# A four-layer graph network on one Trainium2 core: in its last layer, a scan over nodes, the r gate from two half products and the far product in two pieces

## Chip, cores and metric

The kernel runs on 1 core of one Trainium2 chip, in float32 throughout. The metric is the device time of one execution in microseconds (us); the median of several runs is quoted.

## What is computed

64 graphs of 128 nodes with 128 features pass four layers, each followed by a residual and a layer norm. The change lies in the last one, a scan over the nodes in order. Cut to it, the reference is:

```python
d = jnp.sum(adj, axis=-1)
dinv = jnp.where(d != 0, 1.0 / jnp.where(d != 0, d, 1.0), 0.0)
norm_adjT = jnp.swapaxes(adj, 1, 2) * dinv[:, :, None]
def step(h, i):
    x = jnp.take(h_e, i, axis=1)
    row = jnp.take(norm_adjT, i, axis=1)
    x_par = jnp.einsum('bj,bjd->bd', row, h)
    iou = x @ W_ioux.T + b_ioux + x_par @ W_iouh.T + b_iouh
    r, z = jnp.split(iou, 2, axis=1)
    r, z = (jax.nn.sigmoid(r), jax.nn.sigmoid(z))
    hc = jnp.tanh(x @ W_coux.T + b_coux + x_par * r @ W_couh.T + b_couh)
    h_new = z * x_par + (1.0 - z) * hc
    return jax.lax.dynamic_update_slice(h, h_new[:, None, :], (0, i, 0)), None
h_out, _ = jax.lax.scan(step, h_e, jnp.arange(n))
```

Node n+1 needs the new h of node n wherever an edge joins them, so the 128 steps are a chain.

## The kernel before

Three layers run first, as matmuls over pairs of graph tiles and over small joint groups, and then `gated_scan` (L1524). A tile in the scan holds the 128 features on the partitions and the 64 graphs along the row, so one node is 128x64, and a "row" below is the 64 columns of one node.

The 128 nodes go in 4 spans of 32, a span in 4 blocks of 8 (`S`). Ahead of a span matmuls build `sums`, what each of its nodes receives from nodes outside the span. Within the span, node n gives to later nodes in three ways. The next node n+1 gets its share at once. The nodes n+2 up to at most three nodes into the next block get theirs from the far product, `far` = `coefs` times h (L1786): 9 rows for the first node of a block down to 2 for its last, and 6 down to none in the last block of a span. Nodes beyond get theirs through the block's transposed h and the `spread` matmuls, which a correction (L1833, five steps of a span) adds to `sums`.

`x_par` of the next node is made in two parts, so that little is left to do once the tanh is there:

- x(n+1) = early + late; early = sums[n+1] + coef·z·x(n) and late = coef·(1−z)·hc.

Order is set by hand: each engine has its own loop over spans and nodes, its queue runs in the order of the code, and semaphores tie the queues. Step n of each:

- VectorE (`after_tanh` of the node before, L1764 to L1789, then L1813 to L1845): late (L1770), fresh = (1−z)·hc (L1771), x (L1775), h = fresh + z·x (L1780), the whole far product (L1786), xr = x·r (L1817), the z products of x and of coef·x (L1821), a correction if due (L1833), early (L1837), near_z = coef·(1−z) (L1838).
- GpSimd: coef·x (L1728), then the first row of the far product into `sums[n+1]` (L1737), then its other rows (L1744), then, in 12 steps of a span, half of a `step_mat` build (L1711), and in the last block of the first three spans a cut of the next span's edges (L150). Early waits for L1737 (`near_added`).
- TensorE: four r matmuls on x, four z matmuls on x (all L1889, from `gate`), the spreads and gates of x that are due, four candidate matmuls on xr (L1889), and a filler against the identity (`keep_busy`, L1916), whose width `free_columns` sets so that a step streams 640 columns.
- ScalarE: sigmoid of r (L1692), sigmoid of z (L1695), tanh (L1698), and once a block the copies of the transposed h (L1679).
- SyncE: stores rows of h and loads the coefficients of the block after the next once a block's far products are made.

`late` and `near_z` stand in PSUM beside the z products, `early`, x and `far` in SBUF. `sums` and h are parts of the buffer that the trace calls hn.

Of the kernel before, what the change touches and what calls it, by code (L numbers as in the profile page):

```python
# [19 lines left out]
P = 128  # L20
B = 64
# [1502 lines left out]
def gated_scan(nc, dram, X, adj, keep, space, x_fm, consts, ahead, near_coefs, x_kept, kept, out):  # L1524

    with ExitStack() as ctx:
# [28 lines left out]
        early = sb("early", [P, B])  # L1555
        far = sb("far", [P, 2, REACH - 1, B])
# [12 lines left out]
        z_near_x, zx, late, near_z = own(0), own(1), own(2), own(3)  # L1569
# [20 lines left out]
        far_ready, near_added, far_added = sem("far_ready"), sem("near_added"), sem("far_added")  # L1590
# [33 lines left out]
        def _(sp):  # L1624
# [21 lines left out]
            for span in range(P // SPAN):  # L1646
                for p in range(BLOCKS):
                    block = span * BLOCKS + p

                    sp.wait_ge(h_nm_ready, 2 * (block + 1))  # L1650
                    sp.wait_ge(base_done, (span + 1) * NG)
                    sp.dma_start(by_node(X[block * S:(block + 1) * S]),
                                 h_nm[:, p].rearrange("p g d -> p (g d)")).then_inc(rows_in, 16)
                    if p == 0 and span + 1 < P // SPAN:
                        sp.wait_ge(sums_ready, span + 1)
                        load_inverse(sp, dram, inverse_fm, span + 1, inverse_in)
                    if p == BLOCKS - 1:

                        sp.wait_ge(rows_in, 16 * (block + 2))
                    if block + 2 < P // S:  # L1660

                        sp.wait_ge(far_ready, span * FAR_NODES + min(S * (p + 1), FAR_NODES))
                        load_coefs(sp, near_coefs, coefs, block + 2, coefs_in)
                sp.wait_ge(normed, span + 1)
                store(span)
                if span + 1 < P // SPAN:
                    load_kept(span + 1)

        @block_of_engines.scalar
        def _(act):  # L1670
# [11 lines left out]
            for span in range(0, P // SPAN):  # L1682
# [5 lines left out]
                for n in range(SPAN):  # L1688
                    p, s = divmod(n, S)
                    turn = span * SPAN + n + 1  # L1690
                    act.wait_ge(r_done, turn)
                    nc.scalar.activation(gate_column(R, n), gate_column(R, n), ACT.Sigmoid,  # L1692
                                         bias=bias[:, 0:1]).then_inc(r_ready, 1)
                    act.wait_ge(z_done, turn)
                    nc.scalar.activation(gate_column(Z, n), gate_column(Z, n), ACT.Sigmoid,  # L1695
                                         bias=bias[:, 1:2]).then_inc(z_ready, 1)
                    act.wait_ge(c_done, turn)
                    nc.scalar.activation(hc[:, n % 2], ps[:, C, n % 2 * B:(n % 2 + 1) * B], ACT.Tanh,  # L1698
                                         bias=bias[:, 2:3]).then_inc(hc_ready, 1)
                    if s == 0 and p:  # L1700
                        lay_rows(span * BLOCKS + p - 1, p - 1)
# [3 lines left out]
        def _(pool):  # L1705
# [13 lines left out]
            for span in range(0, P // SPAN):  # L1719
                for n in range(SPAN):  # L1720
                    p, s = divmod(n, S)
                    turn = span * SPAN + n + 1
                    if n + 1 < SPAN:
                        if s == 0:
# [4 lines left out]
                                                ALU.mult).then_inc(near_x_ready, 1)  # L1729
                    if n and FARS[n - 1] > 0:  # L1730
# [5 lines left out]
                        pool.wait_ge(far_ready, span * FAR_NODES + n)  # L1736
                        nc.gpsimd.tensor_tensor(sums[:, n + 1], sums[:, n + 1], far[:, (n - 1) % 2, 0], ALU.add).then_inc(near_added, 1)  # L1737
                    if n and FARS[n - 1] > 1:

                        rows, count = slice(n + 2, n + 1 + FARS[n - 1]), FARS[n - 1]  # L1740
                        if (p, s) in CORRECTIONS:
                            alone(pool, consts["identity_in"])
                            pool.wait_ge(corr_added, corrections_before(span, p, s) + 1)
                        nc.gpsimd.tensor_tensor(sums[:, rows], sums[:, rows], far[:, (n - 1) % 2, 1:count], ALU.add).then_inc(far_added, 1)  # L1744
# [15 lines left out]
        def _(dve):  # L1760
            nc.vector.tensor_tensor(bias[:], bias_x[:], bias_h[:], ALU.add).then_inc(bias_ready, 1)

            def after_tanh(span, n):
# [4 lines left out]
                if n + 1 < SPAN:  # L1768
                    dve.wait_ge(near_z_ready, step)
                    nc.vector.tensor_tensor(late, near_z, hc[:, n % 2], ALU.mult).then_inc(late_ready, 1)  # L1770
                nc.vector.scalar_tensor_tensor(out=fresh[:], in0=gate_column(Z, n), scalar=1.0, in1=hc[:, n % 2],  # L1771
                                               op0=ALU.subtract, op1=ALU.mult, reverse0=True).then_inc(fresh_ready, 1)
                if n + 1 < SPAN:
                    dve.wait_ge(late_ready, step)
                    nc.vector.tensor_tensor(x_par(n + 1), early[:], late, ALU.add).then_inc(x_ready, 1)  # L1775
# [5 lines left out]
                if FARS[n] > 0:  # L1781
                    if n > 1:

                        dve.wait_ge(far_added, span * REST_NODES + n - 1)
                    dve.wait_ge(h_ready, turn)
                    nc.vector.tensor_tensor(far[:, n % 2, 0:FARS[n]], coef(n, 1, FARS[n]),  # L1786
                                            h_new[:, p % 2, s].unsqueeze(1).broadcast_to([P, FARS[n], B]),
                                            ALU.mult).then_inc(far_ready, 1)

            dve.sem_inc(added, 1)  # L1790
            for span in range(0, P // SPAN):
# [16 lines left out]
                for n in range(SPAN):  # L1808
# [10 lines left out]
                    if n + 1 < SPAN:  # L1819
# [6 lines left out]
                        if (p, s) in CORRECTIONS:  # L1826
# [13 lines left out]
                                                       reverse0=True).then_inc(near_z_ready, 1)  # L1840
                        dve.wait_ge(early_ready, step)
# [28 lines left out]
        def _(pe):  # L1870
# [48 lines left out]
            def free_columns(n):  # L1919

                p, s = divmod(n, S)
                columns = 3 * B + (P if n and s % 2 == 0 else 0) + (P if p and s == 0 else 0)
# [12 lines left out]
            for span in range(0, P // SPAN):  # L1935
# [32 lines left out]
                for n in range(SPAN):  # L1968
# [3 lines left out]
                    pe.wait_ge(x_ready, turn)  # L1972
                    gate(0, R[p % 2], column, x_par(n)).then_inc(r_done, 1)
                    if n:
                        pe.wait_ge(fresh_ready, turn - 1)
                    gate(1, Z[p % 2], column, x_par(n)).then_inc(z_done, 1)
# [187 lines left out]
```

## Time and profile before

| | |
|---|---|
| runs | 1162.51 us median of 3 (1157.18 to 1176.58) |
| the profiled execution | 1156.73 us, of which the profiled span is 1154.9 us |
| busy in the span | PE 967.5 us (84%), DVE 860.3 (74%), POOL 546.0 (47%), ACT 483.3 (42%) |
| mean granted TensorE clock | 0.942 |

PE is TensorE, DVE VectorE, POOL GpSimd, ACT ScalarE. The span runs from the first to the last instruction; 1.8 us of the execution lie around it. A busy share is an average over four layers with different limits, so for a change in the scan only the scan's stretch, about 755 to 1155 us, says something, and there the single step.

### The profile page before, as it was taken

How to read it: one execution, taken by the hardware profiler on the slowest of the kernel's cores; microseconds unless marked ns; L12 is line 12 of the kernel's file. 1: busy time of each engine (PE TensorE's matmuls, PEld its weight loads, DVE VectorE, ACT ScalarE, POOL GpSimd, SP SyncE). 2: the span in 40 equal slices, each digit the busy share in tenths (PEclk: the TensorE clock that was granted, in tenths of full speed). 3: DMA queues.
4: the chain of work that ended last, by engine and by line, in shares of the span. 5: the costliest groups of instructions: out<-in, count | busy, mean ns of one | idle time of the engine just before them, and what ended most of it. 6: DMA issues, size and time to landing. Idle time of an engine off the chain costs nothing. (4 is left out here: it accounts for less than half of the span.)

```text
span 1154.9 us, 22478 instructions
## 1 busy us (share of the span) xinstructions
PE 967.5 (84%) x7517; PEld 632.6 (55%) x7517; DVE 860.3 (74%) x2855; ACT 483.3 (42%) x1130; POOL 546.0 (47%) x809
## 2 busy tenths in 40 slices
PE   8999999999999999995958982577777767776873
PEld 4565656555566565653747862455444544544551
DVE  3567777877677787777356999578878887878886
ACT  3444444444444444443316767633313322331331
POOL 2233534334343444433016756646736655664662
PEclk9999999999999999997989995589979999999997
DMA  5012110202011110200003004505444352734331
GB/s 166 3 40 61 40 38 20 75 10 74 20 40 48 38 41 17 60 15 8 16 20 61 3 14 163 214 2 130 115 142 107 70 124 90 155 89 142 70 79 47
DMA packets 74533, 77.07 MB, mean 67 GB/s; under 512 B 30705, under 2 KB 52529, under 8 KB 73905
## 3 DMA queue, kind: packets, MB, share of 16 engines
q1 hardware_dynamic: 73553, 75.14, 24.3%
q8 instruction: 59, 0.97, 0.4%
q14 instruction: 57, 0.47, 0.2%
q10 hardware_dynamic: 864, 0.49, 0.2%
HBM read 60.03 MB, written 11.38 MB: 62 GB/s over the span
## 5 line engine op out<-in xcount | busy, mean ns | idle before, releaser
L456 POOL TENSOR_TENSOR zh<-z,h 128x512 f32<-128x512 f32 x64 | 96.7, 1511 | 218.2 <-ACT z L391 218.2
L595 DVE TENSOR_TENSOR n<-n,z 128x512 f32<-128x512 f32 x80 | 71.7, 897 | 51.5 <-ACT n L401 51.2
L585 DVE SCALAR_TENSOR_TENSOR n_pre<-ps,b_hh,r 128x512 f32<-128x512 f32 x80 | 59.6, 745 | 65.4 <-ACT r L389 65.4
L389 ACT ACTIVATE r<-ps,b_rz 128x512 f32<-128x512 f32 x80 | 55.0, 687 | 118.5 <-PE ps L731 118.4
L1692 ACT ACTIVATE ps<-ps,bias 128x64 f32<-128x64 f32 x128 | 37.2, 290 | 146.4 <-PE ps L1889 146.4
L1744 POOL TENSOR_TENSOR hn<-hn,far 128x256 f32<-128x256 f32 (+7 forms) x116 | 87.8, 757 | 12.5 <-DVE hn L1833 12.5
L391 ACT ACTIVATE z<-ps,b_rz 128x512 f32<-128x512 f32 x80 | 55.0, 687 | 82.3 <-PE ps L735 82.3
L1889 PE MATMUL ps<-x_near,wh 128*32 128x64 f32 x2048 | 56.4, 229 | 36.3 <-DVE x_near L1775 31.7
L731 PE MATMUL ps<-agg_sb,w_both 128*128 128x512 f32 x160 | 83.0, 600 | 0.0
L686 PEld LDWEIGHTS ps<-h,w_hh 128*128 128x128 f32 x256 | 48.6, 190 | 61.2 <-issue 61.2
L735 PE MATMUL ps<-agg_sb,w_both 128*128 128x512 f32 x160 | 81.7, 592 | 0.0
L733 PE MATMUL ps<-agg_sb,w_both 128*128 128x512 f32 x160 | 81.7, 592 | 0.0
L1889 PEld LDWEIGHTS ps<-x_near,wh 128*32 128x32 f32 x2048 | 35.3, 111 | 79.9 <-DVE x_near L1775 76.1
L1728 POOL TENSOR_TENSOR x_near<-x_near,coefs 128x64 f32<-128x64 f32 x124 | 45.0, 363 | 69.0 <-DVE x_near L1775 37.4
L1786 DVE TENSOR_TENSOR far<-coefs,hn 128x576 f32<-128x576 f32 (+6 forms) x120 | 67.4, 561 | 13.3 <-DVE hn L1780 1.8
L387 ACT COPY agg_sb<-ps 128x512 f32<-128x512 f32 x80 | 46.9, 586 | 71.5 <-PE ps L719 71.5
L686 PE MATMUL ps<-h,w_hh 128*128 128x256 f32 x256 | 76.1, 379 | 0.0
L1916 PE MATMUL ps<-x_fm,identity 128*128 128x64 f32 (+3 forms) x232 | 75.1, 406 | 0.0
L1889 PE MATMUL ps<-xr,wh 128*32 128x64 f32 x1024 | 41.5, 234 | 39.4 <-DVE xr L1817 33.7
L1698 ACT ACTIVATE hc<-ps,bias 128x64 f32<-128x64 f32 x128 | 40.1, 313 | 72.4 <-PE ps L1889 72.4
L719 PEld LDWEIGHTS ps<-edges,h_rows 128*128 128x128 f32 x512 | 66.7, 191 | 3.8
L719 PE MATMUL ps<-edges,h_rows 128*128 128x128 f32 x512 | 67.5, 275 | 0.0
(223 smaller groups left out, 2415.3 us busy)
## 6 DMA issues: line engine op xcount, KB each, us to landing
coefs<-near_coefs SPq DMA_DIRECT2D x16, 320.0 KB, 6.8
coefs<-near_coefs SPq DMA_DIRECT2D x16, 288.0 KB, 7.1
h_in<-in_x_fm SPq DMA_DIRECT2D x16, 256.0 KB, 3.8
x_rows<-in_x_nm SPq DMA_DIRECT2D x16, 256.0 KB, 3.9
adj<-in_adj_nm SPq DMA_DIRECT2D x16, 256.0 KB, 3.0
X<-in_x_nm SPq DMA_DIRECT2D x8, 512.0 KB, 4.1
inverse_fm<-inverse_by_node SPq DMA_DIRECT2D x4, 1024.0 KB, 9.2
coefs<-near_coefs SPq DMA_DIRECT2D x16, 256.0 KB, 7.1
```

Of the source, the lines that this page charges most:

```text
L456: nc.gpsimd.tensor_tensor(zh[:, s, :], z[:, s, :], src[:, s, :], ALU.mult).then_inc(zh_ready, 1)
L585: nc.vector.scalar_tensor_tensor(out=n_pre[:, s, :], in0=ps[:, HN[s], :], scalar=b_hh[:, 2:3], in1=r[:, s, :], op0=ALU.add, op1=ALU.mult). ...
L595: nc.vector.tensor_tensor(n[:, s, :], n[:, s, :], z1[:, s, :], ALU.mult).then_inc(n_scaled, 1)
L686: nc.tensor.matmul(ps[:, HN[s], cols], w_hh[:, 2, :], state[:, s, cols], start=True, stop=True)
L719: one = nc.tensor.matmul(ps[:, SHARED[1 - s], g * P:(g + 1) * P], rows[:, s, g * P:(g + 1) * P], edges[:, s, g * P:(g + 1) * P], start=Tru ...
L731: nc.tensor.matmul(ps[:, R[s], :], w_both[:, layer, 0, :], agg_sb[:, s, :], start=False, stop=True).then_inc(r_done, 1)
L733: nc.tensor.matmul(ps[:, SHARED[s], :], w_both[:, layer, 2, :], agg_sb[:, s, :], start=True, stop=True).then_inc(n_done, 1)
L735: nc.tensor.matmul(ps[:, Z[s], :], w_both[:, layer, 1, :], agg_sb[:, s, :], start=False, stop=True).then_inc(z_done, 1)
L1744: nc.gpsimd.tensor_tensor(sums[:, rows], sums[:, rows], far[:, (n - 1) % 2, 1:count], ALU.add).then_inc(far_added, 1)
L1786: nc.vector.tensor_tensor(far[:, n % 2, 0:FARS[n]], coef(n, 1, FARS[n]), h_new[:, p % 2, s].unsqueeze(1).broadcast_to([P, FARS[n], B]), AL ...
L1889: one = nc.tensor.matmul(ps[rows, bank, column], wh[:, which, rows], moving, start=False, stop=True, skip_group_check=True)
L1916: nc.tensor.matmul(ps[:, TURN, 0:nodes * B], identity[:], x_fm[:, 0:nodes, :], start=True, stop=True, skip_group_check=True)
```

## The change

Five edits, all in `gated_scan`:

1. TensorE makes the r gate of a node (but the first of a span) from four matmuls on early and four on late, which accumulate; the z gate still takes x. `late` moves from PSUM to SBUF for it.
2. ScalarE copies early into PSUM (`early_again`) behind the tanh, and x is added from late and that copy; the addition waits for the copy.
3. VectorE makes only the first row of the far product behind h; the other rows come from `spread_far`, one step later, between near_z and late.
4. GpSimd adds those other rows of node n−2 in step n, behind coef·x and ahead of the first row of node n−1.
5. The filler is 64 columns narrower; two waits of SyncE and those of the far product follow the new semaphores.

```diff
-        z_near_x, zx, late, near_z = own(0), own(1), own(2), own(3)
+        z_near_x, zx, near_z = own(0), own(1), own(2)
+        early_again = ps[:, C, 2 * B:3 * B]
...
                     nc.scalar.activation(hc[:, n % 2], ps[:, C, n % 2 * B:(n % 2 + 1) * B], ACT.Tanh,
                                          bias=bias[:, 2:3]).then_inc(hc_ready, 1)
+                    if n + 1 < SPAN:
+                        act.wait_ge(early_ready, span * NEAR + n + 1)
+                        nc.scalar.copy(early_again, early[:]).then_inc(early_copied, 1)
...
+                    if n > 1 and FARS[n - 2] > 1:
+
+                        rows, count = slice(n + 1, n + FARS[n - 2]), FARS[n - 2]
+                        if divmod(n - 1, S) in CORRECTIONS:
+                            alone(pool, consts["identity_in"])
+                            pool.wait_ge(corr_added, corrections_before(span, *divmod(n - 1, S)) + 1)
+                        alone(pool, consts["identity_in"])
+                        pool.wait_ge(far_ready, span * REST_NODES + n - 1)
+                        nc.gpsimd.tensor_tensor(sums[:, rows], sums[:, rows], far[:, n % 2, 1:count], ALU.add).then_inc(far_added, 1)
                     if n and FARS[n - 1] > 0:
 
                         if n > 1:
                             alone(pool, consts["identity_in"])
                             pool.wait_ge(far_added, span * REST_NODES + min(n - 1, REST_NODES))
                         alone(pool, consts["identity_in"])
-                        pool.wait_ge(far_ready, span * FAR_NODES + n)
+                        pool.wait_ge(first_ready, span * FAR_NODES + n)
                         nc.gpsimd.tensor_tensor(sums[:, n + 1], sums[:, n + 1], far[:, (n - 1) % 2, 0], ALU.add).then_inc(near_added, 1)
-                    if n and FARS[n - 1] > 1:
-
-                        rows, count = slice(n + 2, n + 1 + FARS[n - 1]), FARS[n - 1]
...
-                        nc.gpsimd.tensor_tensor(sums[:, rows], sums[:, rows], far[:, (n - 1) % 2, 1:count], ALU.add).then_inc(far_added, 1)
...
                 if n + 1 < SPAN:
                     dve.wait_ge(late_ready, step)
-                    nc.vector.tensor_tensor(x_par(n + 1), early[:], late, ALU.add).then_inc(x_ready, 1)
+                    dve.wait_ge(early_copied, step)
+                    nc.vector.tensor_tensor(x_par(n + 1), late[:], early_again, ALU.add).then_inc(x_ready, 1)
...
-                        dve.wait_ge(far_added, span * REST_NODES + n - 1)
+                        dve.wait_ge(far_added, span * REST_NODES + min(n - 1, REST_NODES))
+                        dve.wait_ge(near_added, span * FAR_NODES + n - 1)
                     dve.wait_ge(h_ready, turn)
-                    nc.vector.tensor_tensor(far[:, n % 2, 0:FARS[n]], coef(n, 1, FARS[n]),
-                                            h_new[:, p % 2, s].unsqueeze(1).broadcast_to([P, FARS[n], B]),
-                                            ALU.mult).then_inc(far_ready, 1)
+                    nc.vector.tensor_tensor(far[:, n % 2, 0], coef(n, 1, 1).squeeze(1), h_new[:, p % 2, s],
+                                            ALU.mult).then_inc(first_ready, 1)
+
+            def spread_far(span, n):
+
+                p, s = divmod(n, S)
+                nc.vector.tensor_tensor(far[:, n % 2, 1:FARS[n]], coef(n, 2, FARS[n] - 1),
+                                        h_new[:, p % 2, s].unsqueeze(1).broadcast_to([P, FARS[n] - 1, B]),
+                                        ALU.mult).then_inc(far_ready, 1)
...
+                        if n and FARS[n - 1] > 1:
+                            dve.wait_ge(h_ready, turn - 1)
+                            spread_far(span, n - 1)
                         dve.wait_ge(early_ready, step)
...
-                columns = 3 * B + (P if n and s % 2 == 0 else 0) + (P if p and s == 0 else 0)
+                columns = 4 * B + (P if n and s % 2 == 0 else 0) + (P if p and s == 0 else 0)
...
-                    pe.wait_ge(x_ready, turn)
-                    gate(0, R[p % 2], column, x_par(n)).then_inc(r_done, 1)
                     if n:
+                        pe.wait_ge(early_ready, span * NEAR + n)
+                        gate(0, R[p % 2], column, early[:])
+                        pe.wait_ge(late_ready, span * NEAR + n)
+                        gate(0, R[p % 2], column, late[:]).then_inc(r_done, 1)
+                        pe.wait_ge(x_ready, turn)
                         pe.wait_ge(fresh_ready, turn - 1)
+                    else:
+                        pe.wait_ge(x_ready, turn)
+                        gate(0, R[p % 2], column, x_par(n)).then_inc(r_done, 1)
                     gate(1, Z[p % 2], column, x_par(n)).then_inc(z_done, 1)
```

On GpSimd, steps 2 and 3 of the first span stood like this before (hn is `sums`, step_mat the builds):

```order
L1728 TENSOR_TENSOR x_near<-x_near,coefs 128x64 [waits x_par_ready,identity_in]
L1737 TENSOR_TENSOR hn<-hn,far 128x64 [waits identity_in,far_ready,far_added]
L1744 TENSOR_TENSOR hn<-hn,far 128x448
L1711 TENSOR_TENSOR step_mat<-between,same_graph 128x256 [waits pair_done,identity_in]
L1728 TENSOR_TENSOR x_near<-x_near,coefs 128x64 [waits x_par_ready,identity_in]
L1737 TENSOR_TENSOR hn<-hn,far 128x64 [waits identity_in,far_ready,far_added]
L1744 TENSOR_TENSOR hn<-hn,far 128x384
```

and stand like this now:

```order
L1735 TENSOR_TENSOR x_near<-x_near,coefs 128x64 [waits x_par_ready,identity_in]
L1745 TENSOR_TENSOR hn<-hn,far 128x512 [waits far_ready,identity_in]
L1753 TENSOR_TENSOR hn<-hn,far 128x64 [waits identity_in,first_ready,far_added]
L1718 TENSOR_TENSOR step_mat<-between,same_graph 128x256 [waits pair_done,identity_in]
L1735 TENSOR_TENSOR x_near<-x_near,coefs 128x64 [waits x_par_ready,identity_in]
L1745 TENSOR_TENSOR hn<-hn,far 128x448 [waits far_ready,identity_in]
L1753 TENSOR_TENSOR hn<-hn,far 128x64 [waits identity_in,first_ready,far_added]
```

The wide addition has gone from behind the one-row addition to between it and coef·x; the wide one belongs to the node before the one of the one-row addition, so it is a row wider.

On VectorE, from one early to the next in a block, before:

```order
L1837 TENSOR_TENSOR early<-hn,ps 128x64 [waits zx_ready,near_added]
L1838 SCALAR_TENSOR_TENSOR ps<-ps,coefs 128x64
L1770 TENSOR_TENSOR ps<-ps,hc 128x64 [waits near_z_ready,hc_ready,early_ready]
L1771 SCALAR_TENSOR_TENSOR fresh<-ps,hc 128x64
L1775 TENSOR_TENSOR x_near<-early,ps 128x64 [waits late_ready]
L1780 TENSOR_TENSOR hn<-fresh,ps 128x64 [waits fresh_ready,zx_ready]
L1786 TENSOR_TENSOR far<-coefs,hn 128x384 [waits h3_ready,far_added]
L1817 TENSOR_TENSOR xr<-x_near,ps 128x64 [waits x_par_ready,r3_ready]
```

and now:

```order
L1854 TENSOR_TENSOR early<-hn,ps 128x64 [waits zx_ready,near_added]
L1855 SCALAR_TENSOR_TENSOR ps<-ps,coefs 128x64
L1803 TENSOR_TENSOR far<-coefs,hn 128x384 [waits h3_ready]
L1779 TENSOR_TENSOR late<-ps,hc 128x64 [waits near_z_ready,hc_ready,early_ready]
L1780 SCALAR_TENSOR_TENSOR fresh<-ps,hc 128x64
L1785 TENSOR_TENSOR x_near<-late,ps 128x64 [waits early_copied,late_ready]
L1790 TENSOR_TENSOR hn<-fresh,ps 128x64 [waits fresh_ready,zx_ready]
L1797 TENSOR_TENSOR far<-coefs,hn 128x64 [waits h3_ready,near_added,far_added]
L1834 TENSOR_TENSOR xr<-x_near,ps 128x64 [waits x_par_ready,r3_ready]
```

The far product has become a one-row product in its old place (L1797) and a wide one ahead of late (L1803).

## Rows read from the trace of the kernel before

**Rows 1.** Sums: length; busy of PE, PEld, DVE, ACT, POOL; clock; DMA share, GB/s.

```profile
755.00:1155.00 400.00, 288.29 (x4362) 190.96 (x4360) 320.37 (x1381) 116.97 (x423) 232.80 (x464) 0.94 0.39 98
760.00:765.00 5.00, 4.73 (x40) 2.71 (x41) 3.47 (x17) 1.20 (x5) 3.71 (x6) 0.50 0.02 5
```

**Rows 2.** Line L1817 (xr) per span: count, ns min/median/max, first to last start.

```profile
L1817 DVE TENSOR_TENSOR xr<-x_near,ps x32: 206/220/222, 757.5 to 837.2; 128x64 f32<-128x64 f32 x32
...
L1817 DVE TENSOR_TENSOR xr<-x_near,ps x32: 206/220/222, 857.4 to 937.7; 128x64 f32<-128x64 f32 x32
...
L1817 DVE TENSOR_TENSOR xr<-x_near,ps x32: 206/220/223, 957.6 to 1036.5; 128x64 f32<-128x64 f32 x32
...
L1817 DVE TENSOR_TENSOR xr<-x_near,ps x32: 206/220/222, 1056.4 to 1135.4; 128x64 f32<-128x64 f32 x32
```

**Rows 3.** Timeline of VectorE and GpSimd over one wide step: start, length, engine, line.

```profile
1006.02 0.32 POOL L1728 TENSOR_TENSOR x_near<-x_near,coefs 128x64 f32<-128x64 f32 x1
1006.11 0.71 DVE L1786 TENSOR_TENSOR far<-coefs,hn 128x448 f32<-128x448 f32 x1
...
1006.74 0.21 DVE L1817 TENSOR_TENSOR xr<-x_near,ps 128x64 f32<-128x64 f32 x1
...
1006.99 0.32 POOL L1737 TENSOR_TENSOR hn<-hn,far 128x64 f32<-128x64 f32 x1 [0.65 <-DVE far L1786]
...
1007.26 1.00 POOL L1744 TENSOR_TENSOR hn<-hn,far 128x384 f32<-128x384 f32 x1
1007.34 0.22 DVE L1837 TENSOR_TENSOR early<-hn,ps 128x64 f32<-128x64 f32 x1 [0.19 <-POOL hn L1737]
...
1007.48 0.23 DVE L1838 SCALAR_TENSOR_TENSOR ps<-ps,coefs 128x64 f32<-128x64 f32 x1
...
1007.84 0.23 DVE L1770 TENSOR_TENSOR ps<-ps,hc 128x64 f32<-128x64 f32 x1
...
1008.11 0.22 DVE L1775 TENSOR_TENSOR x_near<-early,ps 128x64 f32<-128x64 f32 x1
1008.22 0.72 POOL L1711 TENSOR_TENSOR step_mat<-between,same_graph 128x256 f32<-128x256 f32 x1
...
1008.71 0.65 DVE L1786 TENSOR_TENSOR far<-coefs,hn 128x384 f32<-128x384 f32 x1
...
1008.91 0.63 POOL L1728 TENSOR_TENSOR x_near<-x_near,coefs 128x64 f32<-128x64 f32 x1
```

**Rows 4.** Timeline of a narrow step, the chain through PE and ACT included.

```profile
992.66 0.22 DVE L1775 TENSOR_TENSOR x_near<-early,ps 128x64 f32<-128x64 f32 x1
...
992.93 0.43 PE L1889 MATMUL ps<-x_near,wh 128*32 128x64 f32 x16 [0.46 <-DVE x_near L1775]
993.02 0.32 POOL L1728 TENSOR_TENSOR x_near<-x_near,coefs 128x64 f32<-128x64 f32 x1 [0.64 <-DVE x_near L1775]
993.17 0.45 DVE L1786 TENSOR_TENSOR far<-coefs,hn 128x256 f32<-128x256 f32 x1
...
993.32 0.29 ACT L1692 ACTIVATE ps<-ps,bias 128x64 f32<-128x64 f32 x1 [1.20 <-PE ps L1889]
...
993.64 0.22 DVE L1817 TENSOR_TENSOR xr<-x_near,ps 128x64 f32<-128x64 f32 x1
...
994.24 0.22 DVE L1837 TENSOR_TENSOR early<-hn,ps 128x64 f32<-128x64 f32 x1
994.30 0.31 ACT L1698 ACTIVATE hc<-ps,bias 128x64 f32<-128x64 f32 x1 [0.49 <-PE ps L1889]
...
994.74 0.23 DVE L1770 TENSOR_TENSOR ps<-ps,hc 128x64 f32<-128x64 f32 x1
```

**Rows 5.** Groups by shape, scan only: busy us, mean ns of one, idle before.

```profile
L1744 POOL TENSOR_TENSOR hn<-hn,far 128x512 f32<-128x512 f32 x12 | 15.2, 1266 | 0.0
...
L1744 POOL TENSOR_TENSOR hn<-hn,far 128x64 f32<-128x64 f32 x16 | 5.1, 319 | 0.0
...
L1833 DVE TENSOR_TENSOR hn<-hn,ps 128x320 f32<-128x320 f32 x12 | 5.8, 487 | 1.7 <-POOL hn L1737 1.7
```

More of the change, by code:

```diff
@@ L1555, in gated_scan @@
         early = sb("early", [P, B])
+        late = sb("late", [P, B])
         far = sb("far", [P, 2, REACH - 1, B])
@@ L1589, in gated_scan @@
         fresh_ready = sem("fresh_ready")
-        far_ready, near_added, far_added = sem("far_ready"), sem("near_added"), sem("far_added")
+        early_copied = sem("early_copied")
+        first_ready, far_ready, near_added, far_added = sem("first_ready"), sem("far_ready"), sem("near_added"), sem("far_added")
         h_ready = sem("h3_ready")
@@ L1660, in _ @@
                     if block + 2 < P // S:
-                        sp.wait_ge(far_ready, span * FAR_NODES + min(S * (p + 1), FAR_NODES))
+                        sp.wait_ge(first_ready, span * FAR_NODES + min(S * (p + 1), FAR_NODES))
+                        sp.wait_ge(far_ready, span * REST_NODES + min(S * (p + 1), REST_NODES))
                         load_coefs(sp, near_coefs, coefs, block + 2, coefs_in)
@@ L1735, in _ @@
                         alone(pool, consts["identity_in"])
-                        pool.wait_ge(far_ready, span * FAR_NODES + n)
+                        pool.wait_ge(first_ready, span * FAR_NODES + n)
                         nc.gpsimd.tensor_tensor(sums[:, n + 1], sums[:, n + 1], far[:, (n - 1) % 2, 0], ALU.add).then_inc(near_added, 1)
-                    if n and FARS[n - 1] > 1:
-                        rows, count = slice(n + 2, n + 1 + FARS[n - 1]), FARS[n - 1]
-                        if (p, s) in CORRECTIONS:
-                            alone(pool, consts["identity_in"])
-                            pool.wait_ge(corr_added, corrections_before(span, p, s) + 1)
-                        nc.gpsimd.tensor_tensor(sums[:, rows], sums[:, rows], far[:, (n - 1) % 2, 1:count], ALU.add).then_inc(far_added, 1)
                     if n in builds:
@@ L1769, in after_tanh @@
                     dve.wait_ge(near_z_ready, step)
-                    nc.vector.tensor_tensor(late, near_z, hc[:, n % 2], ALU.mult).then_inc(late_ready, 1)
+                    nc.vector.tensor_tensor(late[:], near_z, hc[:, n % 2], ALU.mult).then_inc(late_ready, 1)
                 nc.vector.scalar_tensor_tensor(out=fresh[:], in0=gate_column(Z, n), scalar=1.0, in1=hc[:, n % 2],
```

## The prediction

> **What bounds the kernel now.** I read the sums by stretch first, then the spacing of one line per span, then the timeline of single steps. The scan's stretch is 400 us of the span, and no engine fills it: VectorE is busy for 320 us, TensorE for 288, GpSimd for 233 [rows 1]. So a chain sets the time. From the first xr to the last of a span lie 31 steps; the four spans take 79.7, 80.3, 78.9 and 79.0 us, together 317.9, or 2.56 a step [rows 2].
>
> A narrow step shows the chain at its shortest [rows 4]: from x to the r matmuls 0.27, to the sigmoid 0.39, to xr 0.32, to the tanh 0.66, to late 0.44, and from late to x 0.27 [rows 3]: 2.35 us. In a wide step VectorE is in the way: the far product of 448 columns holds it from 1006.11 to xr at 1006.74, GpSimd adds its first row at 1006.99, early starts at 1007.34, late at 1007.84 [rows 3]. The other rows are added from 1007.26 to 1008.26, while late, x and h are made, and nobody waits for them. That is what the reader is to see: GpSimd's wide addition is hidden, as it stands behind the addition that early needs.
>
> Two more things stand in these rows. GpSimd's records are real time: the build at 1008.22 starts where the 1.00 us addition ends. And a far product, with both inputs in SBUF, and a GpSimd instruction shut each other out. The product asked for at 1008.71 stands while the build runs to 1008.94 and ends 0.42 later, at 1009.36; coef·x, asked for at 1008.91, after it, ends only at 1009.54, though it needs 0.32 alone. The one of 448 columns ends 0.48 after coef·x does (1006.34). So a product ends 0.015 + 0.067 us per row of 64 columns after it gets its turn, and turns go in the order of asking.
>
> The Trainium skill states the same in "SBUF — State Buffer", section "Who interferes with whom": a Vector instruction with two SBUF inputs and a GpSimd instruction that reads SBUF exclude each other, and whichever issues first holds the shared port for its whole length. The trace agrees (0.42 and 0.48 us after the other's end). By that rule the new one-row product must ask before a GpSimd addition of up to 1.27 us does, or wait for all of it; that is a rival below.
>
> **The change part by part.** I count a step from late to late.
>
> r gate: it no longer waits for x, so the 0.27 from late to x leaves this chain: 0.27 + 0.39 + 0.32 + 0.66 + 0.44 = 2.08. The four matmuls on early run behind the filler while VectorE still works; the filler loses 64 columns for the 64 that they add, so TensorE's load stays.
>
> x waits for one more semaphore. With one it starts 0.04 after late ends (1008.07), late with three 0.13 after near_z ends (1007.71) [rows 3]. So the price lies between 0 and 0.09; I take 0.06. The copy of early on ScalarE is about as long as a sigmoid (0.29 [rows 4]); taking 0.14 for each release, it ends 0.65 after early starts and reaches VectorE at 0.78. By the sum below x stands 0.62 + 0.067 a row behind early, so the copy is late only where the wide product has one or two rows, by 0.09 and 0.02: under 2 us over the scan, not counted. Elsewhere the wide product covers it.
>
> One-row product: asked for 0.51 after x, as far is now [rows 4], it waits for coef·x (0.36 + 0.32 after x) and ends 0.08 later; xr can start 0.08 before that end, as behind far [rows 3], at 0.68 behind x. The r chain brings it at 0.98 behind late, nearly the same. I price it at nothing.
>
> What is late next is on GpSimd. The wide addition of node n−2 now stands between coef·x of step n and the one-row addition that early(n) waits for, and the wide product of n−1 stands between near_z and late. Both are in the ring:
>
> - late to x 0.27 + 0.06; x to coef·x 0.36 [rows 4]; coef·x to the wide addition 0.28, as two neighbours follow on GpSimd (1006.99 to 1007.26);
> - the wide addition A, 0.32 for one row, 1.27 for eight [rows 5], 0.135 a row;
> - its end to the one-row addition, which waits for its semaphore: no row shows it. Neighbours without a wait overlap by 0.04, a wait for another engine costs 0.17 (far's end 1006.82 to 1006.99) [rows 3]. I take the middle, 0.07;
> - the one-row addition to early 0.35; early to near_z 0.14 and the same again to the wide product, 0.28 in all;
> - wide product to late: 0.22 for 64 columns of any such instruction, less 0.067 a row and the 0.08 overlap, leaves 0.07, plus C = 0.067 a row.
>
> The fixed part is 1.74 us; bounds 1.57 (no wait priced, full overlap) and 1.93 (0.09, 0.17, and 0.06 for two waits ahead of late). A step is 1.74 + A + C. Over the eight steps of a block A has 1, 8, 7, 6, 5, 4, 3, 2 rows and C 8, 7, ... 1: the sum of A is 6.34 and of C 2.40. A full block: 8 × 1.74 + 8.74 = 22.66.
>
> A build or cut (0.72 [rows 3]) starts right behind the one-row addition, so the wide product has to wait for it: it ends 0.65 behind early's start, the product asks at 0.28. Price 0.235 where no correction stands between. A correction adds 0.49 + 0.03 [rows 5], for its 192-column form 0.39 by columns.
>
> - Block 0: 2.1 (no far yet) + 2.6 (no wide addition; VectorE alone sets it) + 6 × 1.74 + 7.37 + 4 builds 0.94 = 23.45.
> - Block 1: 22.66 + 0.91 + 2 builds 0.47 = 24.04.
> - Block 2: 22.66 + 0.91 + 4 builds 0.94 = 24.51.
> - Block 3, 7 steps, A of 2, 1, 5, 4, 3, 2, 1 rows, C of 1, 5, 4, 3, 2, 1, 0: 12.18 + 4.79 + 0.52 + 0.88 for cuts in three spans of four = 18.37.
>
> A span is 90.4, four are 361.5, against 317.9: 43.6 us more. SyncE's coefficient loads wait one step longer and have a block's time to land: nothing. The profiled execution took 1156.7 us, so **1200 us**. It lies 5.8 us under the median of the runs shown; the ratio, +3.8%, is what carries over. The bounds of the fixed part, on some 29 steps a span, give 1156.7 + 24 = 1181 and 1156.7 + 66 = 1222.
>
> **The rivals.**
>
> *The wide addition stays hidden (not slower).* If early were not held by it, a step would be 1.70 from late to early + 0.35 + C, at least 2.08: about 18.8 a block, 15.5 in the last, plus 2.3 for corrections and up to 3.2 for builds and cuts a span: 74 to 77 against 79.5, so 1137 to 1149, say 1143. For it: 0.27 really leaves the chain, and VectorE idles in narrow steps. Against it: the order of GpSimd's queue, and records that are back to back [rows 3]. It holds if the additions take under 0.3 us of GpSimd's time; they take 0.32 to 1.27.
>
> *The one-row product loses its turn (slower still).* It asks 0.51 behind x, plus what its third wait costs; the wide addition asks 0.36 + 0.28 = 0.64 behind x. If the wait costs over 0.13, the product, and xr behind it, waits for the whole addition: xr at 1.03 + A behind late, early 0.60 later [rows 4] in place of 1.39 + A, so 0.24 a step on 27 steps a span: 26 us, 1226. For it: 0.13 is a small margin. Against it: all three waits ahead of late together cost 0.13.
>
> *TensorE's clock falls (slower still).* It was granted 0.94 in the scan and 0.50 from 760 to 765 us, where TensorE was busy for 4.73 of 5 us and VectorE got 17 instructions done [rows 1], at nine a step about 2.6 us a step. Longer steps with the same columns leave TensorE idle for longer. If that halves the clock, steps of 2.2 to 2.5 become 2.65: some 0.3 on four steps of a block, 16 blocks: 19 us, 1219.
>
> The Trainium skill's rule, in "TensorE: Matmul & The Clock Gate", section "What's actually happening", is that the array's clock is halved by default and that activity releases it. The first group of rows shows both levels, and by that rule the clock would fall sooner after the change than before.
>
> **How the numbers follow.** Forecast 0.64; product loses its turn 0.12; clock 0.10; hidden 0.09; and 0.05 for a fixed part under its bound, near 1175. About 2% is what a measurement of this kernel tells from no change, here 1133.6 and 1179.9. Slower by more: 0.84 (the forecast but for its lowest end, and two rivals). Within 2%: 0.12, the hidden case but for its best part, and the 0.05. Faster: 0.04. The range runs from 1177 to 1228, the bounds with part of the slower rivals; it leaves out the hidden case.
>
> **What would show it.** Right: GpSimd's wide addition starts 0.28 behind coef·x, early starts some 0.35 behind the one-row addition in nearly all steps, steps 2 to 4 of a block take 3.0 to 3.5 us and the steps at its end 2.3 to 2.5; the r sigmoid starts 0.66 behind late. Wrong: VectorE waits for the tanh (0.44 behind it) in wide steps, or for r ahead of xr; a one-row product of over 0.5 us (turn lost); a clock under 0.9 in the middle of spans. The prediction is wrong if early does not wait for GpSimd in the wide steps.

## The result, and the profile after

| | before | after |
|---|---|---|
| runs | 1160.9 us median of 4 (1157.18 to 1176.58) | 1214.84 us median of 4 (1213.16 to 1217.42) |
| ratio | | 1.0454, interval 1.0390 to 1.0519 |
| the profiled execution | 1156.73 us | 1213.86 us, span 1212.1 us |
| the scan: first to last xr of a span, four added | 318.0 us | 373.2 us |

The change makes the kernel 4.5% slower, and the scan accounts for 55.2 of the profile's 57.1 us. The forecast was 1200 us, its range 1177 to 1228: sign and range held, the time lies 15 us above the forecast, and the forecast ratio of 1.038 just under the measured interval. The time before moves from run to run with its granted clock (1157 us at 0.94, 1185 us at 0.89); beside the experiments its medians were 1167 to 1177 us, so they are compared by ratio to the runs of before beside them.

Line xr (now L1834) per span, as in [rows 2]:

```profile
L1834 DVE TENSOR_TENSOR xr<-x_near,ps x32: 208/220/223, 760.0 to 854.8; 128x64 f32<-128x64 f32 x32
...
L1834 DVE TENSOR_TENSOR xr<-x_near,ps x32: 220/220/222, 874.7 to 966.9; 128x64 f32<-128x64 f32 x32
...
L1834 DVE TENSOR_TENSOR xr<-x_near,ps x32: 220/220/222, 986.9 to 1080.5; 128x64 f32<-128x64 f32 x32
...
L1834 DVE TENSOR_TENSOR xr<-x_near,ps x32: 220/221/222, 1100.4 to 1193.1; 128x64 f32<-128x64 f32 x32
```

A span takes 94.8, 92.2, 93.6 and 92.7 us; 90.4 was forecast.

The timeline of VectorE, GpSimd and ScalarE over a wide step (start, length, engine, line), to lay beside [rows 3]:

```profile
995.24 0.21 DVE L1779 TENSOR_TENSOR late<-ps,hc 128x64 f32<-128x64 f32 x1
...
995.50 0.20 DVE L1785 TENSOR_TENSOR x_near<-late,ps 128x64 f32<-128x64 f32 x1
...
995.85 0.32 POOL L1735 TENSOR_TENSOR x_near<-x_near,coefs 128x64 f32<-128x64 f32 x1 [1.01 <-DVE x_near L1785]
995.89 0.29 ACT L1696 ACTIVATE ps<-ps,bias 128x64 f32<-128x64 f32 x1 [1.15 <-PE ps L1909]
996.04 0.23 DVE L1797 TENSOR_TENSOR far<-coefs,hn 128x64 f32<-128x64 f32 x1
996.12 1.13 POOL L1745 TENSOR_TENSOR hn<-hn,far 128x448 f32<-128x448 f32 x1
...
996.87 0.31 ACT L1702 ACTIVATE hc<-ps,bias 128x64 f32<-128x64 f32 x1 [0.44 <-PE ps L1909]
997.38 0.32 POOL L1753 TENSOR_TENSOR hn<-hn,far 128x64 f32<-128x64 f32 x1
997.66 0.72 POOL L1718 TENSOR_TENSOR step_mat<-between,same_graph 128x256 f32<-128x256 f32 x1
997.74 0.22 DVE L1854 TENSOR_TENSOR early<-hn,ps 128x64 f32<-128x64 f32 x1 [0.97 <-POOL hn L1753]
...
998.01 0.78 DVE L1803 TENSOR_TENSOR far<-coefs,hn 128x384 f32<-128x384 f32 x1
...
998.72 0.21 DVE L1779 TENSOR_TENSOR late<-ps,hc 128x64 f32<-128x64 f32 x1
```

The ring can be read off: late to x 0.26, to coef·x 0.35, to the wide addition 0.27, its 1.13, its end to the one-row addition 0.13, to early 0.36, to the wide product 0.27, to the next late 0.71 (product of six rows beside a build): 3.48 us. The forecast's terms for this step give 1.74 + 1.13 + 0.40 + 0.235 = 3.50. The tanh had been there for 1.5 us when late started. The r sigmoid came 0.65 behind late in place of the 0.93 of before (0.27 late to x, 0.66 to r [rows 3, 4]), and it brings nothing in this step, as the chain waits for early. Over the scan r comes 0.78 behind late in the median.

VectorE's waits for GpSimd and for the tanh in the scan (engine, line, waited for: us in total, times, longest), and the groups by shape:

```profile
DVE early L1854 <- POOL hn L1753: 41.0, 80, 1.2
...
DVE late L1779 <- ACT hc L1702: 3.1, 11, 0.4
```

```profile
L1797 DVE TENSOR_TENSOR far<-coefs,hn 128x64 f32<-128x64 f32 x120 | 28.2, 235 | 15.2
...
L1745 POOL TENSOR_TENSOR hn<-hn,far 128x512 f32<-128x512 f32 x12 | 15.2, 1267 | 0.1
...
L1745 POOL TENSOR_TENSOR hn<-hn,far 128x64 f32<-128x64 f32 x16 | 5.3, 334 | 0.0
```

So early waits for GpSimd in 80 of 124 steps. The 12 wide corrections, which stand ahead of early, wait for the same addition, another 11.7 us. The additions take what they took [rows 5]; they have only moved into the ring. The one-row product takes 0.235 us on average, so it nearly always has the port.

What the forecast lacked is TensorE's clock. Sums of stretches (length; busy of PE, PEld, DVE, ACT, POOL; clock), of the scan as in [rows 1] and of step 29 of two spans:

```profile
755.00:1212.00 457.00, 367.73 (x5276) 240.73 (x5276) 333.92 (x1501) 143.90 (x547) 229.29 (x464) 0.75 0.35 86
962.21:964.70 2.49, 2.12 (x35) 1.13 (x36) 2.02 (x12) 1.08 (x5) 1.74 (x5) 1.00 0.00 0
1074.42:1077.69 3.27, 2.99 (x35) 1.58 (x36) 1.90 (x10) 0.93 (x5) 2.30 (x6) 0.50 0.02 7
```

The scan was granted 0.75 after 0.94. The same step takes 2.49 us at the full level (2.4 GHz) and 3.27 at the half (1.2 GHz), where TensorE is busy for 2.99 of it: there TensorE sets the step (3.27 us too in the last span, where GpSimd has no cut to make and is busy for 1.07). By blocks, the four spans added:

| block | forecast | after | clock of the four |
|---|---|---|---|
| 0 | 93.8 | 95.7 | 0.64 to 0.78 |
| 1 | 96.2 | 98.0 | 0.69 to 0.79 |
| 2 | 98.0 | 98.5 | 0.73 to 0.79 |
| 3 | 73.5 | 81.0 | 0.68 to 0.91 |

7.5 of the 11.7 us over the forecast lie in the last block, whose additions are narrow. Its four spans took 21.3, 18.8, 20.8 and 20.2 us at clocks of 0.68, 0.91, 0.75 and 0.73 (forecast 18.4).

### The profile page after: what moved, and what is told of

Its sections match the earlier page's. It is cut to its first block and busy times, and to the rows that moved or that the text cites. A ratio compares the mean times of both kernels' runs of the same rounds, so it can differ in the third digit from the quotient of the medians.

```text
span 1212.1 us, 24885 instructions
## 1 busy us (share of the span) xinstructions
PE 1047.0 (86%) x8413; PEld 682.3 (56%) x8413; DVE 872.0 (72%) x2971; ACT 510.4 (42%) x1254; POOL 542.5 (45%) x809
## 5 line engine op out<-in xcount | busy, mean ns | idle before, releaser
L1735 POOL TENSOR_TENSOR x_near<-x_near,coefs 128x64 f32<-128x64 f32 x124 | 39.6, 319 | 174.7 <-DVE x_near L1785 143.1
L1936 PE MATMUL ps<-x_fm,identity 128*128 128x384 f32 (+2 forms) x136 | 67.5, 589 | 0.0
L705 PE MATMUL ps<-h,w_hh 128*128 128x512 f32 x128 | 65.5, 594 | 0.0
L728 PE MATMUL ps<-h,w_hh 128*128 128x512 f32 x128 | 65.5, 594 | 0.0
L1909 PE MATMUL ps<-xr,wh 128*32 128x64 f32 x1024 | 47.9, 268 | 17.8 <-DVE xr L1834 16.5
L1909 PE MATMUL ps<-early,wh 128*32 128x64 f32 x992 | 46.6, 270 | 18.2 <-DVE early L1854 18.1
```

Source lines behind the costliest of these rows:

```text
L705: nc.tensor.matmul(ps[:, R[s], :], w_hh[:, 0, :], state[:, s, :], start=True, stop=False)
L728: nc.tensor.matmul(ps[:, Z[s], :], w_hh[:, 1, :], state[:, s, :], start=True, stop=False)
L1909: one = nc.tensor.matmul(ps[rows, bank, column], wh[:, which, rows], moving, start=False, stop=True, skip_group_check=True)
L1936: nc.tensor.matmul(ps[:, TURN, 0:nodes * B], identity[:], x_fm[:, 0:nodes, :], start=True, stop=True, skip_group_check=True)
```

## The experiments

Two theories at first. **Ring:** the wide addition between coef·x and the one-row addition costs its length in each step. **Clock:** the low clock is what costs. The runs of one set were made on one chip with runs of before between them; scan and clock are those of the profiled execution. The diffs below show only the lines that matter, without most of their semaphores.

| kernel | us, median | ratio to before, interval | scan us | clock in it |
|---|---|---|---|---|
| r_gate_alone | 1158.42 | 0.985 (0.983 to 0.987) | 319.1 | 0.92 |
| far_split_alone | 1235.47 | 1.049 (1.047 to 1.052) | 389.8 | 0.68 |
| one_row_added | 1156.06 | 0.984 (0.981 to 0.987) | 316.7 | 0.94 |
| wider_filler | 1204.00 | 1.024 (1.022 to 1.025) | 366.4 | 0.91 |
| — changed_again | 1219.04 | 1.040 (1.033 to 1.048) | 379.6 | 0.71 |
| wide_add_first | 1166.14 | 0.996 (0.992 to 1.000) | 325.7 | 0.92 |
| r_gate_filler | 1155.73 | 0.987 (0.980 to 0.993) | 313.9 | 0.97 |
| before_filler | 1164.23 | 0.991 (0.988 to 0.995) | 322.4 | 0.96 |
| — two_row_first | 1154.83 | 0.995 (0.991 to 0.998) | 312.5 | 0.97 |
| two_row_640 | 1149.26 | 0.987 (0.982 to 0.993) | 309.3 | 0.97 |
| far_split_filler | 1219.35 | 1.046 (1.039 to 1.054) | 381.7 | 0.86 |
| — no_filler | 1211.75 | 1.033 (1.023 to 1.042) | 371.5 | 0.65 |

(A dash begins another set.)

**Which half of the change?** r_gate_alone has edits 1 and 2 and the narrower filler, far_split_alone edits 3 and 4. Against the changed kernel, first the one, then the other:

```diff
-  nc.vector.tensor_tensor(far[:, n % 2, 0], coef(n, 1, 1).squeeze(1), h_new[:, p % 2, s], ALU.mult)
+  nc.vector.tensor_tensor(far[:, n % 2, 0:FARS[n]], coef(n, 1, FARS[n]),
+                          h_new[:, p % 2, s].unsqueeze(1).broadcast_to([P, FARS[n], B]), ALU.mult)
...
-  gate(0, R[p % 2], column, early[:])
-  gate(0, R[p % 2], column, late[:]).then_inc(r_done, 1)
+  gate(0, R[p % 2], column, x_par(n)).then_inc(r_done, 1)
```

> The kernel before with only the r gate's edits: r from early and late, late in SBUF, the copy of early, the narrower filler; far product and GpSimd's order as before. Theory (GpSimd's wide addition made the change slower): nothing of it is in here, so no loss; wide steps stay with VectorE (far product ahead of xr) and lose 0.06 to the second wait, narrow ones gain up to 0.15: 1150 to 1165 us, same as before, clock about 0.94. Rival (the r gate's extra matmuls, or the copy that x waits for, cost the time): 1190 to 1215 us.

> The changed kernel with the r gate as before (r from x, no copy of early, late in PSUM), the far product split as in the change. Theory: the ring through GpSimd's wide addition stays, less the 0.06 of x's second wait, a little more where r is late: the scan takes 40 to 55 us longer than before, 1198 to 1215 us. Rival (the r gate costs the time): about 1160 us.

The whole loss comes with the far split: alone it is as slow as the whole change or slower. The r gate alone lies in its expected range, and 1.5% under the runs of before beside it. Those were granted 0.89 to 0.91 over the kernel, it 0.93; its scan of 319.1 us is no shorter than the 318.0 of the one trace of before (0.94). So its gain may be the clock and not the chain; no run parts the two. far_split_alone missed its time by 20 us, with a clock of 0.68; far_split_filler below takes that up.

**Is it the addition's length?** one_row_added makes the wide addition one row long (the other rows are left out of the sums, so its output is not the reference's):

```diff
-  nc.gpsimd.tensor_tensor(sums[:, rows], sums[:, rows], far[:, n % 2, 1:count], ALU.add)
+  nc.gpsimd.tensor_tensor(sums[:, n + 1], sums[:, n + 1], far[:, n % 2, 1], ALU.add)
```

> The changed kernel whose wide addition on GpSimd is cut to its first row in every step (the other rows of the far product are made and not added, so the output is not the reference's); instructions, order and waits are the same. Theory (the length of that addition stands in the ring): a step is 2.06 + 0.067 a row of the wide product, the scan's steps 311 us in place of 373, 1150 us (1143 to 1162). Rival (the order of the waits, not the addition's length): over 1200. Rival (TensorE's clock): the clock stays at 0.75 in the scan and the time over 1190.

Every other instruction stayed, VectorE's wide product too, and the loss was gone, with the clock back at 0.94. Early still waits in as many steps, but for 0.18 us each in place of 0.51 (same columns as above):

```profile
DVE early L1854 <- POOL hn L1753: 14.3, 80, 0.5
```

**Is it the addition's place?** wide_add_first moves L1735 (coef·x) behind the wide addition, whose length is untouched; changed_again is the changed kernel as it is.

```diff
+  nc.gpsimd.tensor_tensor(sums[:, rows], sums[:, rows], far[:, n % 2, 1:count], ALU.add)
   nc.gpsimd.tensor_tensor(x_near[:, n % 2, 0], x_par(n), coef(n, 0, 1).squeeze(1), ALU.mult)
-  nc.gpsimd.tensor_tensor(sums[:, rows], sums[:, rows], far[:, n % 2, 1:count], ALU.add)
```

> The changed kernel with GpSimd's wide addition moved ahead of coef times x, so that it can start when the wide product is made and not 0.9 us after late. Theory (the addition is late because it stands behind coef times x, which waits for x): early comes 1.08 us plus the addition behind late in place of 1.39, up to 0.3 us less in the steps with three rows and more, some 27 us less in all: 1178 to 1198 us. Rival (coef times x and the one-row product, now late behind the addition, take it all back, or VectorE waits for the shared port): 1205 to 1225 us.

> The changed kernel as it is, as the reference of this set. 1205 to 1225 us; scan steps 370 to 378 us at a granted clock of 0.75 to 0.80 in the scan.

changed_again is in its range of time, its clock and scan just outside theirs. The swap gives back 53 us, twice what I expected: the clock came back with the shorter steps (0.71 to 0.92). Beside wider_filler below, which has the changed kernel's order at a like clock (0.91, another chip), the scan is still 41 us shorter, so most of it is the place. Early now waits for GpSimd for 1.2 us in all, after 41.0. Part of a wide step of wide_add_first:

```profile
964.96 0.22 DVE L1779 TENSOR_TENSOR late<-ps,hc 128x64 f32<-128x64 f32 x1
...
965.19 1.27 POOL L1738 TENSOR_TENSOR hn<-hn,far 128x512 f32<-128x512 f32 x1 [1.95 <-DVE far L1803]
...
965.66 0.87 DVE L1797 TENSOR_TENSOR far<-coefs,hn 128x64 f32<-128x64 f32 x1
966.41 0.33 POOL L1744 TENSOR_TENSOR x_near<-x_near,coefs 128x64 f32<-128x64 f32 x1
```

The addition now starts 0.23 us behind late, in place of 0.88 above, and runs beside late, x and h. The price of the prediction's second rival (the one-row product loses its turn) is to be seen here: the product asks behind the addition, takes 0.87 us and ends 0.07 behind its end (966.46). That is the rule of the Trainium skill, "SBUF — State Buffer", section "Who interferes with whom", that whoever issues first holds the shared port for its whole instruction; the trace agrees. It is still far cheaper than the addition in the ring.

**How much is the clock?** wider_filler gives TensorE 256, 256, 128 and 64 columns more in steps 2 to 5 of a block; far_split_filler does the same to far_split_alone; no_filler returns 0 there, in the changed kernel.

```diff
-  return max(0, 640 - columns) // B * B
+  wide = {2: 256, 3: 256, 4: 128, 5: 64}.get(s, 0)
+  return max(0, 640 + wide - columns) // B * B
```

> The changed kernel with 256 more filler columns in the third and fourth step of a block, 128 in the next and 64 in the one after, so that TensorE's columns follow the longer steps. Theory (the ring gives 361 us of scan steps, the granted clock the 12 us above that): granted clock in the scan from 0.75 to over 0.9, scan steps from 373 to about 363 us, 1203 us. Rival (the clock's fall is hidden behind GpSimd): clock up, time the same, 1212 to 1216. Second rival (the filler is in the way of the r matmuls): slower than 1216.

> The changed kernel without its filler: the columns that only keep TensorE busy are left out in every step. What the clock costs could come in two ways. By backlog: at the low clock TensorE still streams the last step's filler and spreads when late arrives, and the r gate stands behind them; in the changed kernel the r sigmoid comes over 0.1 us later than its best place (0.65 us behind late) in 73 of 124 steps, 27.8 us in all. Then without the filler the granted clock falls further, to 0.5 to 0.65 in the scan, and yet the time does not rise: r late by over 0.1 us in under 40 steps, scan 362 to 378 us, 1203 to 1219 us. By the matmuls themselves: at the low clock the gates on the path take longer each, wherever the filler is; then r, z and the candidate are late in nearly every step, the scan is 385 us or more and the time 1225 us or more.

wider_filler returned the clock to 0.91 and the scan to 366.4 us, 5 above the forecast's 361.5; its last blocks add up to 75.1 us. So the clock's part of the 55 us is 7 us or more (373.2 to 366.4). Step by step it is some 8.6: that much longer are the changed kernel's steps than the same ones of wider_filler at the full level, and 8.0 of it lie in 12 of 120 steps. The ring's sum holds where the clock was full: the blocks of wider_filler at 1.00 throughout took 23.5, 24.1 (twice) and 24.6 us, forecast 23.45, 24.04 and 24.51, and last blocks with cuts 18.9 and 18.8, without 17.7 (18.37 on average). And where GpSimd sets the step the level doesn't matter: from the late ahead of node 12 to the next took 3.29 us at 0.50 in all four spans of the changed kernel, 3.29 and 3.30 at 1.00 in wider_filler.

no_filler shows how the low clock costs. Its scan and the same step 29 as above:

```profile
758.00:1193.00 435.00, 347.09 (x5090) 238.15 (x5090) 320.02 (x1441) 141.82 (x544) 224.73 (x455) 0.65 0.35 88
1073.91:1076.40 2.49, 1.72 (x33) 1.01 (x34) 2.07 (x11) 0.98 (x5) 1.74 (x5) 0.50 0.03 10
```

At the half clock the step takes 2.49 us without the filler, as at the full clock with it. So such a step costs by its backlog at the low clock, the filler that stands ahead of the next gates. Clock, scan and time came as expected by backlog; the count of late steps did not: r is over 0.1 us late in 95 steps, not under 40, but its median is only 0.12 us behind its best, so the gates' own matmuls cost little. Over the scan little is left of the gain (371.5 and 373.2 us): the last blocks take 76.4 us in place of 81.0, the others 2.9 more. 75 of 124 steps have a mean clock under 0.55 without the filler and 42 with it; that this is what takes the gain back is argued, not shown.

> The far split alone (r gate as before) with the filler of wider_filler: 256, 256, 128 and 64 columns more in steps 2 to 5 of a block. far_split_alone stood 20 us above the 1198 to 1215 us that I had given it, with a granted clock of 0.68 in the scan. If those 20 us are the clock, the scan is 362 to 372 us, its clock over 0.88 and the time 1200 to 1212 us, near wider_filler's 1204. If the r gate on x holds the ring (a cause of its own), the scan stays over 380 us and the time over 1220 at the better clock.

This came out between the theories: the scan, 381.7 us, is on the rival's side, the time just under its bound. Beside runs of another chip, the better clock gave back 8 us of far_split_alone's scan, and wider_filler, which differs in the r gate alone, is 15 us shorter. The first step of a block (node 8) on TensorE, VectorE and ScalarE:

```profile
898.36 1.06 PE L1922 MATMUL ps<-identity,hn 128*128 128x128 f32 x4
898.37 0.21 DVE L1778 TENSOR_TENSOR x_near<-early,ps 128x64 f32<-128x64 f32 x1
...
899.35 0.43 PE L1902 MATMUL ps<-x_near,wh 128*32 128x64 f32 x16
...
899.99 0.31 ACT L1693 ACTIVATE ps<-ps,bias 128x64 f32<-128x64 f32 x1
```

The gates stand behind the transposes, and r comes 1.62 us behind x in place of 0.66 [rows 4]. But the gates from halves stand behind them too, as the first step of a block at 0.50 in wider_filler shows (VectorE, TensorE, the r sigmoid):

```profile
1055.61 0.22 DVE L1779 TENSOR_TENSOR late<-ps,hc 128x64 f32<-128x64 f32 x1
...
1055.66 1.06 PE L1929 MATMUL ps<-identity,hn 128*128 128x128 f32 x4
...
1056.65 0.44 PE L1909 MATMUL ps<-early,wh 128*32 128x64 f32 x8
...
1057.38 0.29 ACT L1696 ACTIVATE ps<-ps,bias 128x64 f32<-128x64 f32 x1
```

This step took 3.72 us from late to late, the one above 3.70. Over 120 steps from late to late far_split_filler is 14.0 us longer; only 2.0 of them lie in the 65 steps that both kernels ran at the full level. So most of the difference goes with the clock (0.86 against 0.91), and at the full level the r gate on x costs about 2 us. Whether it also costs more at the low level is open: r is over 0.1 us later than its best in 36 steps, against 28 in wider_filler (over all steps 22.5 and 13.2 us), but more of those steps had the low clock.

**Versions meant to beat both.** r_gate_filler and before_filler stream 768 columns a step (768 for 640 in the line above). two_row_first makes the first product two rows wide and adds it ahead of the wider addition, which so has two steps; the product of the other rows reads a second copy of h in PSUM; 768 columns. two_row_640 is the same with 640.

```diff
-  nc.vector.tensor_tensor(far[:, n % 2, 0], coef(n, 1, 1).squeeze(1), h_new[:, p % 2, s], ALU.mult)
+  nc.vector.tensor_tensor(h_again, fresh[:], zx, ALU.add).then_inc(h_again_ready, 1)
+  nc.vector.tensor_tensor(far[:, n % 2, 0:FIRSTS[n]], coef(n, 1, FIRSTS[n]),
+                          h_new[:, p % 2, s].unsqueeze(1).broadcast_to([P, FIRSTS[n], B]), ALU.mult)
```

> Only the r gate's edits on the kernel before, with 128 more filler columns a step. Theory (at the full clock the shorter chain from late to r saves 0.10 to 0.15 us in the narrow steps, the wide ones lose 0.06): clock in the scan from 0.91 to over 0.97, scan steps from 319 to 308 to 313 us, 1143 to 1153 us, faster than the kernel before by 1 to 2%. Rival (the filler delays the r matmuls on early): 1160 or more at a clock near 1.

> The kernel before with 128 more filler columns a step and nothing else. Theory (it loses a few us to the clock, and more on some chips): clock in the scan over 0.97, scan steps 313 to 317 us, 1150 to 1160 us. Rival (TensorE has no room for the columns): slower than the kernel before.

> The change with three things altered: the first product has two rows, GpSimd adds them ahead of everything wider (so the wide addition, now of the rest, stands behind the addition that early waits for and has two steps to be done), the rest product reads a second copy of h in PSUM, and TensorE streams 768 columns a step. If the loss came from the wide addition in the ring, the ring is now late to h and its copy 0.8 us, product 0.3, wait for it 0.17, addition to early 0.35 + 0.13, early to late 0.35 + 0.067 a row of the rest: 2.1 to 2.5 us a step, scan 295 to 312 us, 1135 to 1152 us, ratio 0.97 to 0.985. Rival: a wide product between near_z and late costs what it took from behind h, wherever the additions stand; then the scan is that of the r gate alone with filler or more, 314 to 325 us, 1155 to 1166 us.

> The same as two_row_first with TensorE's 640 columns a step left as they are. If the clock matters only where steps are long, the scan's clock is over 0.92 here and the time within 4 us of two_row_first. If the filler carries the gain, the clock is under 0.88 and the time 6 to 15 us above two_row_first.

The copy in PSUM does what it is for. In two_row_640 a product that reads it ran inside a GpSimd addition (960.07 to 961.21) without waiting for its end, where the product with both inputs in SBUF shown above had to:

```profile
960.07 1.14 POOL L1766 TENSOR_TENSOR hn<-hn,far 128x448 f32<-128x448 f32 x1
960.25 0.54 DVE L1817 TENSOR_TENSOR far<-coefs,ps 128x384 f32<-128x384 f32 x1
```

With the additions in this order the far split no longer costs, but two_row_first missed its range: its scan of 312.5 us and 1154.83 us lie between the theory's and the rival's, as most steps take 2.2 to 2.8 us (3.0 with a correction), not 2.1 to 2.5. Both kernels with 768 columns and no far split brought less than expected, and 768 in place of 640 costs two_row_first 5.6 us. two_row_640, r_gate_filler and r_gate_alone are faster than the runs of before beside them by 1.3 to 1.5%; their intervals overlap, so whether a far split in the right order adds anything to the r gate is not settled. Part of this is the low clock of those runs of before: against before at its best, 1157 us at 0.94, only two_row_640 is clearly faster, by 0.7%.

## Why the prediction held in its sign and range, and missed in its time

- **The ring through GpSimd** was right: in place (wide_add_first) and in length (one_row_added). The first brings back 53 us of 1219.04, the second the whole loss, the clock's part included in both.
- **The fixed part of 1.74 us** was right partly by luck, with two errors that cancel: from the wide addition's end to the one-row addition, which waits for it, it took 0.13 us (median of 116), not 0.07 (still within the bounds, −0.04 to 0.17), and x's second wait nothing (late to x 0.27 in the median, as before), not 0.06. The terms A, C, builds and corrections give 3.50 for 3.48 above.
- **The r gate off the path** was right for the changed kernel in wide steps. Not foreseen: that TensorE's backlog delays r from halves as well, so that it came 0.66 behind late, as named, only in the steps without one (0.78 in the median).
- **Wide addition hidden:** refuted, 41.0 us of waits of early (by its own terms its price was 1135 to 1148 us, not 1137 to 1149). **One-row product loses its turn:** did not come, 0.235 us a product; with another order of the additions it did.
- **The clock** is the step that missed. I put it at nothing in the sum and set it beside the forecast as a rival with a chance of 0.10; it came on top, with some 8.6 of the 11.7 us over the forecast, since the longer steps themselves lower it. The sign that I had named for it came, a clock under 0.9 in the middle of spans: the four spans were granted 0.69 to 0.78. Its size came from one count, 2.65 us for a step at the half clock [rows 1]; the traces have 3.05 to 3.27 for narrow steps there. And it is dear only where GpSimd doesn't cover it: 7.5 of the 11.7 us lie in the last block. The rival's 1219 us was nearer to 1214.84 than the forecast, but by luck: it charged 0.3 us on 64 steps, where some 8.0 us were lost in 12. That the time lies in the range, and even under the 1222 us that the fixed part's bounds give, is partly luck too, as those bounds are for waits on semaphores and hold nothing for the clock.

## What to carry over

On an in-order engine that feeds a chain, put work with slack behind the operation that the chain waits for, not ahead of it: the same additions cost 53 us more in the one place than in the other (41 at a like clock). When a change lengthens steps whose TensorE work is fixed, count the clock as a term of the sum, not as an alternative to it, and price it in the steps that nothing else covers. A filler works both ways: it holds the clock up, and in a step at the low clock it is what the next gate waits for.

## What the hardware showed beyond expectation

- Where GpSimd waits for its own addition's semaphore, the next starts 0.13 us behind that addition's end (996.12 + 1.13 to 997.38). Where its waits were met beforehand, neighbours overlapped: the wide addition started 0.27 behind coef·x, which takes 0.32.
- One step ran 2.49 us at the full clock with filler, 3.27 at the half with it, and 2.49 at the half without it. The Trainium skill, "TensorE: Matmul & The Clock Gate", section "What's actually happening", has it that activity releases the clock; the traces agree (0.65 without filler, 0.75 with, 0.91 with more). Here the higher clock isn't by itself the shorter time.
